# A two-layer gated transformer kernel: layer 0's bias on TensorE without a meeting of the engines, weight scales among the updates, four of sixteen product splits on GpSimd

## The chip, the core and the metric

The kernel is written for one core of a Trainium2 chip and launched once. Its five engines (TensorE or PE, VectorE or DVE, ScalarE or ACT, GpSimd or POOL, SyncE or SP, which only starts transfers here) each run their own list of instructions in the order in which the program writes them, and meet only at semaphores. The metric is the device time of one launch in microseconds, median of several runs.

## What is computed

Sixteen batches of 128 tokens x 128 features pass through two layers, each a gated cross attention on a context of 128 tokens and a gated feed-forward part. Cut to what matters here:

```python
# layer 0, cross attention: enc = layernorm(x), ctx = ctx_1024
Sim   = (enc @ w1)[:, :, None] + (ctx @ w2)[:, None, :] + einsum('bid,bjd->bij', enc * w3, ctx) + b_sim
hq    = einsum('bij,bjd->bid', softmax(Sim, axis=2), ctx)
hc    = einsum('bi,bid->bd', softmax(max(Sim, axis=2), axis=1), enc)
feats = concatenate([enc, hq, enc * hq, enc * hc], axis=-1)
x     = x + tanh(g_xattn[0]) * (feats @ W_qv + b_qv)
# layer 0, feed-forward: each pair of batches gets its own weights
g     = mean(relu(layernorm(x) @ gate_w1.T + gate_b1) @ gate_w2.T + gate_b2)
mW1, mW2 = W1 + sum_e g_e TW1[e], W2 + sum_e g_e TW2[e]          # likewise b1, b2
x     = x + tanh(g_ffn[0]) * (gelu(layernorm(x) @ mW1.T + mb1) @ mW2.T + mb2)
# layer 1, cross attention with normalized queries and keys (16 heads of 64), then
# layer 1, feed-forward: 4 groups choose 128 of 512 rows as queries and 64 as keys, attend
# with 8 heads and one null key and value per head, weights w_q, w_kv, w_out, null_kv
```

## The kernel before, in words

**Stages.** Layer 0's cross attention takes the batches in four groups ("flows") of four. A group has two PSUM banks; by `bank[0]` and `bank[1]` of a flow the code means its own two. Per group the work is: mean, variance and norm of x; turns of x and the context; similarities with an added row part; row maximum, exponentials, sums; the attended context; the weights of the mean token (`w_enc`); `project` (three products per batch into the group's second bank); `residual` on VectorE; a second norm; `turn_out` and `gate_hidden` for the gate of the feed-forward part. Then TensorE mixes the expert weights, sixteen updates follow (`up` and `down` on TensorE, gelu on ScalarE, `add_ffn` on VectorE), and after them layer 1 begins: steps -3, -2 and -1 start the first batches and prepare the weights, steps 0 to 15 do the rest in a loop. A step is a list written by hand for each engine: `go(stage, b, part)` does a stage for batch b if there is such a batch, and `at(i, n)` puts something into step n alone. For batch b, `x_...` stages are cross attention and `f_...`, `null_...` and `key...` stages feed-forward.

**Order.** No scheduler moves anything: the order is that of the calls, for each engine apart. The orders of layer 0's stages are the long lists of calls per engine.

**The bias** `b_qv` is loaded broadcast to 128 partitions. GpSimd multiplies it with the gate (`shift_row`, L455) and adds it to x of each group in `shifted` (L471), one 128x512 addition per group; `residual` waits for that (`a_shift`). SyncE loads it and the projection weights W_qv on the semaphore `ld_sim`, which ScalarE's queue also raises by the loads of w_sim and b_sim; the first two groups' contexts follow behind these on ScalarE's queue.

**The meeting.** `meet` (L316 to 319) stands at the end of layer 0's cross attention in all five lists: each engine drains, adds 1 to `phase` and waits for 5.

**Weight products.** Layer 1's feed-forward uses the products wq x wkv (`wqk`) and wo x wvo (`wvo`) in two f16 parts. Twenty "turns" n, numbered 0 to 19, go through banks 4 to 7 (bank 4 + n % 4): turns 0 to 3 transpose w_out, 4 to 11 are wqk, 12 to 19 wvo. `turn` (L1604) and `turn_pair` (L1618) are TensorE's part. ScalarE's `kept` (L681 and 684) writes the transposed weights or, scaled by a power of two, the high f16 half of a product; VectorE's `kept` (L1116) takes the scaled product once more, subtracts the high half and writes the low half. The scale comes from maxima over the weights: `column` (L1072) makes one per weight on VectorE, `spread_weights` (L1091 to 1093) and `spread_max_weights` on TensorE (L1655) bring it to all partitions, `weight_scales` (L1100 to 1110) forms the powers. Beside these stand the small transposes of the gate weights and null tokens (`turn_small`, L1624 and 1626, `kept_small` on VectorE, L1123 to 1132) and the null parts (`turn_key_parts`, `turn_value_parts`, 16 products each at L1634, then `turn_null_keys` and `turn_null_values`), all in the preparation, mostly in step -2.

GpSimd's other work there: `inverse_root` (L449), the split of the projection weights into halves (L499 and 501), the context halves per batch (`context`, L507), and one half of each batch's products of attention weights (`x_weights`, L516).

## Time and profile before

| | |
|---|---|
| median of 3 runs (lowest to highest) | 692.91 us (692.54 to 695.84) |
| the profiled execution: its time | 693.13 us |
| its span in the trace | 691.1 us |
| TensorE busy / VectorE / ScalarE / GpSimd | 92% / 85% / 78% / 27% |
| granted TensorE clock over the span, full speed being 1 | 0.972 |

The span is what the trace covers; 2.0 us of the execution lie outside it. A busy share is an average over stages that have different limits, so it doesn't say which engine sets the pace of a stage. In the page's table of 40 slices (17.3 us each) VectorE shows 8 and 9 tenths in the second and third, that is in layer 0's cross attention, where TensorE shows 8 and 8; TensorE is at 9 in the fifth to eighth, the mixing and the updates. In the ninth, 138 to 155 us, TensorE shows 7 tenths and VectorE 9. From the twelfth slice on TensorE is at 9 nearly everywhere. The granted clock is at 8 tenths in the second slice and at 7 in the tenth and eleventh, 155 to 190 us.

In a timeline a row begins with its start in us from the span's start, its length, the engine and the line; a row with x4 stands for four instructions in a row, and its length goes from the first start to the last end. In brackets stands how long the engine had been idle before it and what released it. PEclk in a table of windows is the granted clock: 1.00 is 2.4 GHz and 0.50 is 1.2 GHz.

### The profile page before, as it was taken

What the parts mean: (1) busy time and instruction counts of PE and PEld (TensorE: products, weight loads), DVE (VectorE), ACT (ScalarE), POOL (GpSimd) and SP (SyncE); (2) the same over time, 40 slices, a digit from 0 to 9 for tenths busy, and PEclk for the clock granted to TensorE, in tenths of its full rate; (3) what the DMA queues carried; (4) which work ended last, traced back from release to release, by engine and by line L of the source; (5) the groups of instructions that cost most, each with busy time, mean ns of one, the idle gap of its engine ahead of it and who ended that gap; (6) DMA issues with size and microseconds to landing.
All of it is one profiled execution on the core that took longest, in us unless ns stands there. A gap on an engine that the chain in (4) does not pass through costs nothing.

```text
span 691.1 us, 18144 instructions
## 1 busy us (share of the span) xinstructions
PE 634.1 (92%) x6335; PEld 493.3 (71%) x6335; DVE 587.3 (85%) x1813; ACT 540.4 (78%) x1914; POOL 185.8 (27%) x214
## 2 busy tenths in 40 slices
PE   3886999976798999999999999999999999999977
PEld 2874888754575777676777777776767777777746
DVE  5894767795789999999999999999999999989673
ACT  5557366476488988988888989889888989898845
POOL 3441028302121322224041313222240413131211
PEclk9899999997799999999999999999999999999999
DMA  6653052000000000000000000000000000000000
GB/s 158 156 124 112 2 161 84 1 2 1 1 2 1 3 5 0 4 0 3 4 0 4 0 4 0 4 0 4 4 0 4 0 4 0 4 0 5 5 1 9
DMA packets 13637, 15.11 MB, mean 22 GB/s; under 512 B 2178, under 2 KB 10779, under 8 KB 13348
## 3 DMA queue, kind: packets, MB, share of 16 engines
q1 hardware_dynamic: 11716, 14.16, 7.8%
q10 hardware_dynamic: 1888, 0.53, 0.3%
q8 instruction: 19, 0.31, 0.2%
q14 instruction: 14, 0.11, 0.1%
HBM read 13.64 MB, written 1.05 MB: 21 GB/s over the span
## 4 chain that ended last, share of the span: by engine, by line
PE 77%; DVE 8%; ACT 6%; issue 5%; DMA 1%; POOL 1%; ACTq 0%; POOLq 0%; DVEq 0%
PE bank L1830 8%; PE bank L1798 7%; PE bank L1787 6%; PE bank L1661 5%; PE bank L1662 5%; PE bank L1663 5%; PE bank L1714 5%; PE bank L1816 5%; PE bank L1728 4%; PE bank L1735 4%; PE bank L1721 4%; PE bank L1697 2%; PE bank L1748 2%; PE bank L1564 2%; PE bank L1707 2%
## 5 line engine op out<-in xcount | busy, mean ns | idle before, releaser
L516 POOL TENSOR_TENSOR merge_region<-merge_region,late_region 128x512 f32<-128x512 f32 x64 | 71.7, 1120 | 106.4 <-DVE late_region L1236 106.4
L716 ACT ACTIVATE merge_region<-bank,late_region 128x128 f32<-128x128 f32 x256 | 89.8, 391 | 0.1
L765 ACT ACTIVATE early_region<-bank,late_region 128x64 f32<-128x64 f32 x256 | 76.5, 336 | 0.1
L531 POOL TENSOR_TENSOR early_region<-early_region,late_region 128x512 f32<-128x512 f32 x32 | 34.4, 1076 | 148.9 <-DVE late_region L1345 148.9
L1830 PEld LDWEIGHTS bank<-expert_region,early_region 128*128 128x128 f32 x512 | 62.9, 192 | 4.7 <-ACT early_region L783 0.9
L1830 PE MATMUL bank<-expert_region,early_region 128*128 128x128 f32 x512 | 64.0, 275 | 0.4 <-ACT early_region L783 0.4
L1798 PE MATMUL bank<-expert_region,w1n 128*128 128x512 f32 x128 | 63.8, 603 | 0.0
L449 POOL TENSOR_TENSOR late_region<-late_region,minus_half 128x1 f32<-128x1 f32 (+1 forms) x40 | 26.2, 654 | 135.5 <-DVE late_region L1169 117.6
L716 ACT ACTIVATION_READ_ACCUMULATOR merge_region<-bank,late_region 128x1 f32 x256 | 59.3, 232 | 0.0
L765 ACT ACTIVATION_READ_ACCUMULATOR early_region<-bank,late_region 128x1 f32 x256 | 58.9, 230 | 0.0
L1721 PEld LDWEIGHTS bank<-ident,merge_region 128*128 128x128 f32 x256 | 32.2, 143 | 31.4 <-issue 24.2
L1231 DVE TENSOR_REDUCE late_region<-bank 128x4 f32<-128x512 f32 x64 | 43.6, 680 | 7.7 <-PE bank L1714 6.5
L1787 PE MATMUL bank<-wvo,merge_region 128*64 128x512 f16 x384 | 48.0, 387 | 0.0
L1661 PE MATMUL bank<-merge_region,wqk 128*128 128x64 f16 x512 | 47.8, 195 | 0.0
L1662 PE MATMUL bank<-merge_region,wqk 128*128 128x64 f16 x512 | 47.8, 195 | 0.0
L1663 PE MATMUL bank<-merge_region,wqk 128*128 128x64 f16 x512 | 47.8, 195 | 0.0
L1661 PEld LDWEIGHTS bank<-merge_region,wqk 128*128 128x128 f16 x512 | 45.9, 99 | 0.4 <-DVE merge_region L1293 0.3
L1662 PEld LDWEIGHTS bank<-merge_region,wqk 128*128 128x128 f16 x512 | 45.8, 99 | 0.2
L1663 PEld LDWEIGHTS bank<-merge_region,wqk 128*128 128x128 f16 x512 | 45.8, 99 | 0.0
L696 ACT ACTIVATE merge_region<-bank 128x512 f32<-128x512 f32 x64 | 39.0, 612 | 7.9 <-PE bank L1663 7.7
L757 ACT ACTIVATE expert_region<-bank,late_region 128x512 f32<-128x512 f32 x64 | 43.0, 691 | 1.7 <-PE bank L1787 0.9
L1198 DVE TENSOR_REDUCE late_region<-merge_region 128x8 f32<-128x512 f32 x64 | 42.5, 683 | 2.0 <-ACT merge_region L696 0.3
(326 smaller groups left out, 1884.3 us busy)
## 6 DMA issues: line engine op xcount, KB each, us to landing
expert_region<-in_L_ffn_TW SPq DMA_DIRECT2D x4, 1024.0 KB
x_all<-in_x SPq DMA_DIRECT2D x4, 256.0 KB, 6.3
expert_region<-in_L_ffn_w_out SPq DMA_DIRECT2D x1, 1024.0 KB, 15.2
out_x<-w1n SPq DMA_DIRECT2D x16, 64.0 KB, 1.5
early_region<-in_ctx SPq DMA_DIRECT2D x2, 256.0 KB, 10.3
early_region<-in_ctx ACTq DMA_DIRECT2D x2, 256.0 KB, 9.5
wq<-in_L_xattn_Wq SPq DMA_DIRECT2D x1, 512.0 KB
wk<-in_L_xattn_Wk SPq DMA_DIRECT2D x1, 512.0 KB
```

The costliest lines, as they stand in the source:

```text
L516: nc.gpsimd.tensor_tensor(part, part, rinv[:, 4 * j:4 * j + 4].unsqueeze(2).to_broadcast([P, 4, S]), ALU.mult).then_inc(t["x_pn"].sem, 1)
L716: ins = nc.scalar.activation(Pm[:, 4 * j + h, :], bank[S_BANK[j]][:, h * S:(h + 1) * S], ACT.Exp, bias=nmx[:, 4 * j + h:4 * j + h + 1], ac ...
L757: nc.scalar.activation(vo[:, 4 * g:4 * g + 4, :], bank[VO_BANK[g]][:, :].rearrange("p (c d) -> p c d", c=4), ACT.Copy, scale=kvs[:, g:g + ...
L765: ins = nc.scalar.activation(P2[:, g, at], bank[T_BANK[g]][:, at], ACT.Exp, bias=nm2[:, g, h:h + 1], accum_out=den[:, g, h:h + 1])
L1231: nc.vector.reduce_max(nmx[:, 4 * j:4 * j + 4], bank[S_BANK[j]][:, :].rearrange("p (h s) -> p h s", h=4), AX.X, negate=True).then_inc(t["x ...
L1661: mm(out, s_hi, m_lo, start=True, stop=False)
L1662: mm(out, s_hi, m_hi, start=False, stop=False)
L1663: return mm(out, s_lo, m_hi, start=False, stop=True)
L1721: ins = tr(bank[PT_BANK[j]][:, h * S:(h + 1) * S], Pm[:, 4 * j + h, :], ident[:, :])
L1787: ins = mm(bank[VO_BANK[g]][half, :], xsel2[:, tok, g, :], wvo[:, part, at:at + 4, :], start=(n == 0), stop=(n == 2))
L1798: mm(bank[T_BANK[g]][:, :], xT2, xw[:, GH * g:GH * (g + 1), :], start=True, stop=True).then_inc(r["r_S"].sem, 1)
L1830: ins = mm(y_out_ps, PT2[:, 4 * F8_ORDER[n] + c, :], vo[:, 4 * F8_ORDER[n] + c, :], start=(n + c == 0), stop=False)
```

## The change

Layer 0's cross attention: the bias becomes a product of a row of ones with the bias row that opens each group's accumulation; `shift_row`, `shifted` and the wait for them go; the bias row is loaded to one partition, on the new semaphore `ld_out` that it shares with W_qv; ScalarE's queue loads the contexts ahead of w_sim and b_sim. `meet` goes; TensorE waits for the gate sums (`a_hsum`) and for the transposed gate weights instead. All engines' lists of layer 0 are written in another order.

Updates and preparation: the small transposes and copies come before the first update; `column(3)`, `spread_weights`, the three products of `spread_max_weights` and `weight_scales` stand among the last updates. The turns get new numbers: wqk is 0 to 7, the transposes 8 to 11, wvo 12 to 19. Of the sixteen products, numbers 3, 7, 14 and 17 (`POOL_TURNS`) are written by ScalarE in f32 to a scratch area, and GpSimd casts the high half from it and subtracts for the low half; `lows(n)` counts the low halves that VectorE has made up to turn n. The null parts move from step -2 to step -1. The core of the diff:

```diff
+POOL_TURNS = (3, 7, 14, 17)
...
+        def lows(n):
+            return 4 + sum(1 for t in range(n + 1) if (t < 2 * G or t >= 3 * G) and t not in POOL_TURNS)
...
-            load(bqv, b_qv.partition_broadcast(P), ld_sim)
-            load(wqv, W_qv.rearrange("(c p) o -> p c o", p=P), ld_sim)
+            load(bqv[0:1, :], b_qv.rearrange("(u d) -> u d", u=1), ld_out)
+            load(wqv, W_qv.rearrange("(c p) o -> p c o", p=P), ld_out)
...
+            def turn_parts(i, n):
+                pool.wait_ge(prep_ev_act.sem, n + 1)
+                nc.gpsimd.tensor_copy(prep_to(n, 0), scaled_turns[i]).then_inc(pool_hi.sem, 1)
+                pool.wait_ge(pool_hi.sem, i + 1)
+                nc.gpsimd.tensor_tensor(prep_to(n, 1), scaled_turns[i], prep_to(n, 0), ALU.subtract).then_inc(pool_lo.sem, 1)
...
             def residual(g):
...
-                dve.wait_ge(a["a_shift"].sem, g + 1)
...
+            kept_small()
             for b in range(B - NS):
                 add_ffn(b, b % NS)
...
+            column(3, wo_nat.rearrange("p g f -> p (g f)"))
             add_ffn(B - NS, 0)
-            column(3, wo_nat.rearrange("p g f -> p (g f)"))
-            for s in range(1, NS):
-                add_ffn(B - NS + s, s)
...
+            spread_weights()
+            add_ffn(B - NS + 1, 1)
+            add_ffn(B - NS + 2, 2)
+            weight_scales()
+            add_ffn(B - NS + 3, 3)
...
+                if at(i, -3):
+                    kept(0, 1, 2, 4, 5, 6)
...
                 if at(i, -2):
-                    weight_scales(), kept(4, 5, 6, 7)
+                    kept(12, 13)
...
             def project(g):
...
+                mm(by_batch(w.bank[1]), ones_row, bqv[0:1, :].unsqueeze(1).to_broadcast([1, GB, D]), start=True, stop=False)
                 for q in range(GB):
                     to = w.bank[1][:, q * S:(q + 1) * S]
-                    mm(to, w.hqT[:, q, :], wqv[:, 1, :], start=True, stop=False)
+                    mm(to, w.hqT[:, q, :], wqv[:, 1, :], start=False, stop=False)
...
-            meet(pe)
+            pe.wait_ge(a["a_hsum"].sem, B // GB)
+            pe.wait_ge(prep_ev.sem, 4)
...
             for b in range(B):
+                if b == 2:
+                    pe.wait_ge(m["m_b1"].sem, 2)
...
+                if b == B - 3:
+                    spread_max_weights()
...
                 if at(i, 0):
-                    pe.wait_ge(prep_ev.sem, 4 + 4 * G + 5)
+                    pe.wait_ge(prep_ev.sem, lows(TURNS - 1) + 5)
+                    pe.wait_ge(pool_lo.sem, len(POOL_TURNS))
...
+                if at(i, -1):
+                    turn_value_parts()
+                    turn_key_parts()
...
                 if at(i, -2):
-                    turn_pair(12), turn_pair(14), turn_pair(16), turn_pair(18), turn_small(), turn_key_parts(), turn_value_parts()
+                    turn_pair(18)
```

Layer 0 on VectorE from the third norm to the row maxima; L913, L929, L934, L940 and L946 are the norm, `weigh`, the row maximum, `spread_max` and the inverse sums. Before:

```order
L913 TENSOR_SCALAR merge_region<-x_all,late_region 128x128 x8
L929 TENSOR_SCALAR merge_region<-merge_region,wsim 128x512
L934 TENSOR_REDUCE late_region<-bank0 128x4
L929 TENSOR_SCALAR merge_region<-merge_region,wsim 128x512 x2
L934 TENSOR_REDUCE late_region<-bank2 128x4
L946 RECIPROCAL late_region<-late_region 128x4
L940 SCALAR_TENSOR_TENSOR late_region<-bank1,bsim,late_region 128x4
L941 COPY merge_region<-late_region 128x512
L934 TENSOR_REDUCE late_region<-bank4 128x4
L934 TENSOR_REDUCE late_region<-bank6 128x4
L940 SCALAR_TENSOR_TENSOR late_region<-bank3,bsim,late_region 128x4
```

and in the changed kernel, where the same stages are L915, L931, L936, L942 and L948:

```order
L915 TENSOR_SCALAR merge_region<-x_all,late_region 128x128 x8
L903 TENSOR_SCALAR late_region<-late_region 128x4
L931 TENSOR_SCALAR merge_region<-merge_region,wsim 128x512 x2
L915 TENSOR_SCALAR merge_region<-x_all,late_region 128x128 x4
L931 TENSOR_SCALAR merge_region<-merge_region,wsim 128x512
L936 TENSOR_REDUCE late_region<-bank0 128x4
L936 TENSOR_REDUCE late_region<-bank2 128x4
L942 SCALAR_TENSOR_TENSOR late_region<-bank1,bsim,late_region 128x4
L943 COPY merge_region<-late_region 128x512
L942 SCALAR_TENSOR_TENSOR late_region<-bank3,bsim,late_region 128x4
L943 COPY merge_region<-late_region 128x512
```

The row maxima of groups 0 and 1 now follow each other, and two spreads of them stand ahead of the inverse sums.

VectorE at the end of the updates, before. L1044 is `add_ffn`, L1072 `column`, L1166 to 1185 the centring of batch 0 and 1, L1100 the beginning of the scales:

```order
L1044 SCALAR_TENSOR_TENSOR x_all,tot_a<-bank6,gates,x_all 128x128
L1044 SCALAR_TENSOR_TENSOR x_all,tot_a<-bank7,gates,x_all 128x128
L1356 SCALAR_TENSOR_TENSOR head_scales<-head_scales 128x1
L1166 SCALAR_TENSOR_TENSOR w1n<-tot_a,x_all 128x128
L1167 SCALAR_TENSOR_TENSOR w2n,late_region<-w1n 128x128
L1169 TENSOR_SCALAR late_region<-late_region 128x1
L1091 TENSOR_TENSOR w_small<-w_small 128x1
L1092 COPY merge_region<-w_small 128x128
L1093 COPY merge_region<-w_small 128x256
L1185 TENSOR_SCALAR merge_region<-w1n,late_region 128x128
L1166 SCALAR_TENSOR_TENSOR w1n<-tot_a,x_all 128x128
L1167 SCALAR_TENSOR_TENSOR w2n,late_region<-w1n 128x128
```

and in the changed kernel, where these are L1046, L1074, L1178 to 1197 and L1088, L1136 is the low half of a product and L1079 to 1081 is `spread_weights`:

```order
L1074 TENSOR_REDUCE w_small<-expert_region 128x1
L1046 SCALAR_TENSOR_TENSOR x_all,tot_a<-bank4,gates,x_all 128x128
L1079 TENSOR_TENSOR w_small<-w_small 128x1
L1080 COPY merge_w_region<-w_small 128x128
L1081 COPY merge_w_region<-w_small 128x256
L1046 SCALAR_TENSOR_TENSOR x_all,tot_a<-bank5,gates,x_all 128x128
L1046 SCALAR_TENSOR_TENSOR x_all,tot_a<-bank6,gates,x_all 128x128
L1088 TENSOR_REDUCE w_small<-bank0 128x3
```

The maximum of the last weight and the three rows of `spread_weights` stand ahead of the fourteenth update's addition, the scales ahead of the sixteenth; the centring follows six low halves further down.

VectorE ahead of batch 0's roots, before (L1198 sums of squares, L1206 to 1212 the roots, L1123 to 1132 the small copies):

```order
L1116 SCALAR_TENSOR_TENSOR wvo<-bank4,w_small,wvo 128x512
L1116 SCALAR_TENSOR_TENSOR wvo<-bank5,w_small,wvo 128x512
L1116 SCALAR_TENSOR_TENSOR wvo<-bank6,w_small,wvo 128x512
L1116 SCALAR_TENSOR_TENSOR wvo<-bank7,w_small,wvo 128x512
L1206 TENSOR_TENSOR late_region<-late_region,eps_qk 128x32
L1208 TENSOR_SCALAR late_region<-late_region 128x32
L1209 TENSOR_SCALAR late_region<-late_region 128x32
L1210 TENSOR_TENSOR late_region<-late_region 128x32
L1211 SCALAR_TENSOR_TENSOR late_region<-late_region 128x32
L1212 SCALAR_TENSOR_TENSOR late_region<-late_region 128x32
L1123 COPY wrT<-bank4 128x8
```

and in the changed kernel, where the sums are L1210 and the roots L1218 to 1224:

```order
L1201 TENSOR_TENSOR merge_region<-bank1,merge_region 128x128
L1210 TENSOR_REDUCE late_region<-merge_region 128x8 x2
L1136 SCALAR_TENSOR_TENSOR wvo<-bank7,w_small,wvo 128x512
L1136 SCALAR_TENSOR_TENSOR wvo<-bank4,w_small,wvo 128x512
L1210 TENSOR_REDUCE late_region<-merge_region 128x8 x2
L1218 TENSOR_TENSOR late_region<-late_region,eps_qk 128x32
L1220 TENSOR_SCALAR late_region<-late_region 128x32
L1221 TENSOR_SCALAR late_region<-late_region 128x32
L1222 TENSOR_TENSOR late_region<-late_region 128x32
L1223 SCALAR_TENSOR_TENSOR late_region<-late_region 128x32
L1224 SCALAR_TENSOR_TENSOR late_region<-late_region 128x32
```

Two low halves of wvo instead of four stand between the last sums, the small copies are gone from behind the first root, and the remaining low halves come later.

On GpSimd a cast and a subtraction (`turn_parts`) now stand ahead of each of the first two context copies, the third pair at the beginning of step -1, and the fourth in step -1 behind batch 0's four products of attention weights.

## Rows read from the trace of the kernel before

**Rows 1.** Timeline of layer 0: start us, us, engine, line, operation, count

```profile
16.23 5.28 DVE L913 TENSOR_SCALAR merge_region<-x_all,late_region 128x128 f32<-128x128 f32 x8
16.93 2.50 POOL L471 TENSOR_TENSOR x_all<-x_all,late_region 128x512 f32<-128x512 f32 x2
...
53.21 1.11 DVE L913 TENSOR_SCALAR merge_region<-x_all,late_region 128x128 f32<-128x128 f32 x4
```

**Rows 2.** Windows of layer 0: stretch, us, PE, PEld, DVE, ACT, POOL busy, PEclk, DMA, GB/s

```profile
20.00:24.00 4.00, 2.65 (x15) 2.43 (x13) 3.93 (x7) 1.86 (x7) 2.36 (x2) 0.68 0.25 61
24.00:28.00 4.00, 4.00 (x19) 4.00 (x20) 1.83 (x4) 1.85 (x12) 1.01 (x1) 0.50 0.76 187
```

**Rows 3.** Timeline at the end of layer 0

```profile
66.40 0.44 ACT L637 ACTIVATE merge_region<-bank,gb 128x128 f32<-128x128 f32 x1
67.01 0.21 PE L1536 MATMUL bank<-hsum,gw2T 128*8 128x16 f32 x2 [1.70 <-ACTq L318]
```

**Rows 4.** Timeline of the scales and the first and last weight products

```profile
138.60 0.55 DVE L1100 TENSOR_REDUCE w_small<-bank 128x3 f32<-128x384 f32 x1
...
140.55 2.42 ACT L684 ACTIVATE wqk<-bank,w_small 128x512 f16<-128x512 f32 x4 [2.19 <-PE bank L1618]
...
152.42 2.73 DVE L1116 SCALAR_TENSOR_TENSOR wvo<-bank,w_small,wvo 128x512 f16<-128x512 f32 x4
```

**Rows 5.** Timeline of batch 0's roots, the null products and the first values

```profile
155.06 0.18 DVE L1206 TENSOR_TENSOR late_region<-late_region,eps_qk 128x32 f32<-128x32 f32 x1
...
156.40 0.17 DVE L1123 COPY wrT<-bank 128x8 f32<-128x8 f32 x1
...
157.76 0.20 DVE L1210 TENSOR_TENSOR late_region<-late_region 128x32 f32<-128x32 f32 x1
157.78 1.94 PE L1634 MATMUL bank<-expert_region,merge_region 128*32 128x128 f32 x32 [4.18 <-DVE nvd L1132]
...
159.13 0.69 DVE L1221 TENSOR_TENSOR merge_region<-bank,late_region 128x512 f32<-128x512 f32 x1
...
161.36 0.39 PE L1661 MATMUL bank<-wk,merge_region 128*128 128x512 f16 x1
```

**Rows 6.** Timeline of TensorE in layer 0's last projection and the gate products

```profile
52.07 0.49 PE L1489 MATMUL bank<-attn_region,merge_region 128*128 128x128 f32 x2 [0.72 <-DVE merge_region L968]
...
54.85 0.60 PE L1496 MATMUL bank<-ident,merge_region 128*128 128x128 f32 x4
...
57.67 1.96 PE L1502 MATMUL bank<-early_region,gw1T 128*128 128x512 f32 x4 [0.52 <-ACT gw2T L623]
```

**Rows 7.** DMA view, 54 to 56 us

```profile
DMA packets 16, 0.26 MB, mean 131 GB/s; under 512 B 0, under 2 KB 0, under 8 KB 0
```

**Rows 8.** Timeline of two equal copies on VectorE in layer 0

```profile
27.05 1.26 DVE L941 COPY merge_region<-late_region 128x512 f32<-128x512 f32 x1
...
30.06 0.43 DVE L941 COPY merge_region<-late_region 128x512 f32<-128x512 f32 x1
```

**Rows 9.** Timeline at the end of the updates

```profile
129.93 2.28 DVE L1072 TENSOR_REDUCE w_small<-expert_region 128x1 f32<-128x2048 f32 x1
...
137.54 0.94 PE L1655 MATMUL bank<-ident,merge_region 128*128 128x128 f32 x6
```

**Rows 10.** Timeline of GpSimd's split of the projection weights

```profile
114.71 1.04 POOL L499 TENSOR_TENSOR merge_w_region<-value_region,p_small 128x512 f32<-128x512 f32 x1 [0.90 <-ACT value_region L667]
...
115.83 1.16 POOL L501 TENSOR_TENSOR value_region<-merge_w_region,value_region 128x512 f16<-128x512 f32 x1
```

**Rows 11.** Windows of 1 us around the norms (columns as in rows 2)

```profile
157.00:158.00 1.00, 0.22 (x5) 0.20 (x9) 0.92 (x7) 0.00 (x0) 0.00 (x0) 0.50 0.00 0
163.00:164.00 1.00, 0.95 (x8) 0.46 (x6) 0.00 (x0) 1.00 (x3) 0.00 (x0) 1.00 0.00 0
173.00:174.00 1.00, 1.00 (x6) 0.65 (x5) 0.98 (x1) 0.82 (x3) 0.93 (x1) 0.50 0.00 0
```

**Rows 12.** Timeline of TensorE where batch 0's weights are turned

```profile
169.80 0.66 PE L1721 MATMUL bank<-ident,merge_region 128*128 128x128 f32 x4 [2.49 <-POOL merge_region L516]
```

313 lines of the change are left out of this document (166 added, 147 removed).

## The prediction, made before the changed kernel was run

> **What bounds the kernel now.** The program runs through five stages: layer 0's cross attention (0 to 67 us of the span), the mixing of the expert weights (to 92), the sixteen feed-forward updates (to 135.7), the preparation of layer 1's weight products together with the first pieces of batch 0 (to about 197), and a loop over the batches. The change leaves the mixing's own work and the loop's body alone, so I read the two outer stages that it touches, each by what ends last in it.
>
> In layer 0 I took the chain of waits, the table of 4 us windows and the timeline. From 16 to 57 us the chain runs through VectorE. It is nearly always busy there, but not always with work. The four normalizations of a group take 1.11 us alone; the eight of groups 2 and 3 take 5.28 us, while GpSimd adds the bias row to the residual beside them (2.50 us for its first two of four) [rows 1]. From 24 to 28 us VectorE works 1.83 of 4 us, as it waits for TensorE, which is at half clock [rows 2]. At the end ScalarE carries the chain to its last gate activation (66.40, 0.44 long), and TensorE goes on at 67.01 [rows 3].
>
> In the preparation I followed VectorE and TensorE side by side. The scales end when ScalarE can write the first scaled product, at 140.55; VectorE's sixteen low halves end at 155.1 (the last four take 2.73 us); only then come batch 0's roots, from 155.06, with small copies in their middle from 156.40, and the first norm at 159.13. TensorE, idle 4.18 us before, runs the null products from 157.78 and reaches batch 0's values at 161.36, after the norms they need [rows 4, 5].
>
> **The change part by part.** The sum is made against the profiled execution: 693.13 us, of which 691.1 are its span. The median of the runs shown is 692.91, so the difference is noise.
>
> Layer 0, the bias. GpSimd loses the row of shifts and the four 128x512 additions. What VectorE gets back is 5.28 - 2 x 1.11 = 3.1 us [rows 1]; it is all on the path, since VectorE has no gap from 16.2 to 21.5. TensorE gains four products of one row against 512 columns. Two f32 products of 128x512 took 1.96 us [rows 6], so one is 0.9 us, four 3.6 us. They stand in front of each projection. I take 0 for them: a projection of one group takes 52.07 to 54.85, 2.8 us [rows 6], with the bias 3.7, and VectorE, which has residual, mean weights, sums and norms to do for each group, should still pace that part. If TensorE paces, they cost up to 3.6 us. Below zero they can't go, as nothing is saved on TensorE.
>
> Layer 0, the order. Two groups' similarities now follow each other on TensorE ahead of the third group's turn, and VectorE takes both row maxima in a row, so the 4.00 - 1.83 = 2.2 us in which it stood from 24 to 28 us should go [rows 2]. Between nothing and 2.2 I take 2.2: TensorE has the whole stretch from 16 us on to get ahead, and no later step of VectorE waits for less. What is late next is a group's exponentials. The context loads of ScalarE's queue go ahead of the similarity weights' load; context comes a little sooner, the weights later, and they are needed only for the first products with them, after the first turn. I put that at nothing, plus or minus 0.5.
>
> The meeting. ScalarE's last activation ends at 66.84 and TensorE starts at 67.01 [rows 3], so the meeting of all engines costs 0.2 us at most. I take 0.1. What is late next is the expert weights' load: its large packets (16 of 16 KB) still flow in 54 to 56 us [rows 7], and the mixing, now 2.2 us behind the first gate product, would want them at about 64. The cover is thick enough for this gain, and not for twice as much.
>
> Sum for layer 0: -3.1 - 2.2 - 0.1 = -5.4. Ends: -1.5 (TensorE paces) and -8 (VectorE also loses its waits beside GpSimd's other products, as in [rows 8]).
>
> Updates and scales. The small transposes and the copies of the gate weights go ahead of the first update; TensorE waits for ScalarE's activation there, and VectorE idles in every update. Nothing. The maximum of the last weight (2.28 us) and the three spread products go among the last four updates [rows 9]. A row of six that holds the three lasts 0.94 us on TensorE [rows 9], so I take 0.6 for them on the engine that is the bound there, and a wait of some 0.4 for VectorE: the updates end 1.0 us later. The scales' chain of small operations (138.60 to 140.55, 2.0 us [rows 4]) starts when the fifteenth update is added, by my estimate at 135.3, and ends at 137.3. With 1.0 us for the first pair of products, the first scaled product can be written at 138.3 instead of 140.55.
>
> From there to the first norm: 159.13 - 140.55 = 18.6 us before [rows 4, 5]. Four low halves leave VectorE: (2.73 - 0.74) / 3 = 0.66 us each, 2.6 in all [rows 4]. The small copies leave: 157.76 - 156.40 = 1.4. Batch 0's and 1's centring, that stood before the scales, now falls behind the first six low halves: an estimate of +2.0 for some eight small operations with a root of GpSimd between. A turn of the output weights now waits for low halves as well as for copies: an estimate of +0.6. So 17.2 us, and the norm starts at 155.5: -3.6. What the conversions on GpSimd could add is rival B.
>
> GpSimd's part: a cast and a subtraction of 128x512 each. The trace has no such cast; a product of that size took 1.04 us and a subtraction that writes f16 took 1.16 [rows 10]; between half the first and 1.2 I take 1.04, so 2.2 per turn. The first two lie ahead of batch 0's and batch 1's context copies, which are wanted only by the keys of those batches, behind the turns on TensorE. The third and fourth lie behind a context copy and behind batch 0's weights; the first reader is step 0, some 20 us on. Nothing on the path. If the cover went, each turn would add its 2.2 us.
>
> TensorE at the norms. Before, the values started at 161.36, 1.5 us after the norm and its follower were done, held by the null products [rows 5]. Now these are in step -1, and the values can start behind the first norm (155.5 + 0.7): up to -5.2 by here. But TensorE stands idle ahead of it for over 4 us as before, and after such idling the granted clock is 0.50 (157 to 158 us, the lower of its two levels, 1.2 GHz), while at 163 to 164 it is 1.00 again [rows 11]; before, the null products stood in that slow stretch, and now values and turns do: an estimate of 2.0 us back, as what took 3.4 us from the values to the scores in the trace stands half in it. -3.2 at the first scores. In step -1 TensorE was idle 2.49 us ahead of the weights' turns at 169.80 [rows 12], and the clock was 0.50 again at 173 to 174 [rows 11]; the null products (two of 1.9 us) now fill that gap, while ScalarE's exponentials end the stretch anyway, so the slow stretch should go: -1.2, half of the 2.5 us or so that it lasts. Sum for this stage, with the later updates in it: -4.4; ends -2 and -6.
>
> **Total:** 693.1 - 5.4 - 4.4 = **683.3 us**.
>
> **The rivals.** A. TensorE paces layer 0: projections and bias take 3.7 us a group, and some of them run at 0.50. For it: VectorE is relieved by 3.1 us while TensorE gets 3.6 more. Against: TensorE has gaps before each projection. Then layer 0 gives 0 to -1.5, the slow stretches stay, and the time is 693.1 - 0.6 - 2.5 = 690.
>
> B. GpSimd holds VectorE. A copy on VectorE of 0.43 us took 1.26 beside a GpSimd product [rows 8], so VectorE operations do wait for GpSimd. The new conversions on GpSimd run beside the centring in step -2; two holds of 1.1 us give 685.5. The Trainium skill, SBUF — State Buffer, section "Who interferes with whom", states that VectorE and GpSimd share a port pair as an exclusive lock: whoever starts first keeps it for a whole instruction, and a VectorE instruction is exposed if it has two SBUF inputs or runs in a two-port mode. By that rule the low halves, with one input in PSUM, are free of it and the centring is not; the copy's row agrees.
>
> C. The clock stays full through the norms and VectorE gets all its stalls back: -8 and -6: 679.
>
> D. Slower. All four projections fall into a half-clock stretch. From about 33 us (an estimate) four groups of 2 x 3.7 us, with 4.5 us for what stands between them, end at 67, where the last projection now ends at 54.85 [rows 6]: 12 us later than before. With -4.4 after it: 701. It decides from the point where TensorE's part exceeds 22 us. For it: half clock in 24 to 28 us [rows 2]. Against: the last projection ran in 2.8 us.
>
> E. The change does not do what it says: GpSimd's halves come too late and step 0 waits. They have the whole of step -1; I give it nothing.
>
> **How the numbers follow.** Forecast 0.57; A 0.13; B 0.12; C 0.14; D 0.04. A measurement of this kernel can tell 0.5%, 3.5 us, from no change. Forecast, B and C are faster by more, and a quarter of A: 0.86. Within 0.5%: 0.10. Slower: 0.04. The range takes in B, most of C and of A, and the ends of the terms (-3.5 to -14): 678 to 690.5.
>
> **What would show it.** Right: the first gate product near 61.5 instead of 67.01; normalizations in fours of 1.1 us; the first scaled product 7.5 to 8 us earlier than 140.55; the first norm some 9 us earlier than 159.13; no half clock where the weights of batch 0 are turned. Wrong: a residual that waits for TensorE, a long wait for the expert weights at the mixing, or centring of over 1 us beside GpSimd's conversions.

## The result, and the profile after

| | before | changed |
|---|---|---|
| median of 18 runs each, us | 694.12 | 690.74 |
| lowest to highest, us | 690.9 to 697.18 | 687.93 to 691.96 |
| ratio (95% interval) | | 0.9941 (0.9929 to 0.9953) |
| span of the profiled execution, us | 691.1 | 688.4 |

The change makes the kernel 0.6% faster, 3.4 us by the medians and 2.7 us by the two profiled spans. The forecast was 9.8 us, and the range ended at 690.5, just under the median. The two traces can be laid side by side at six marks, and the differences add up to that of the spans.

| stage, between marks that both traces have | before, us | changed, us | difference | forecast |
|---|---|---|---|---|
| start to the first gate product (67.01; 63.54) | 67.01 | 63.54 | -3.47 | -5.4 |
| to the last up-projection (129.55; 130.88) | 62.54 | 67.34 | **+4.80** | 0 |
| to the first scaled product (140.55; 139.50) | 11.00 | 8.62 | -2.38 | -2.25 |
| to the first norm of batch 0 (159.13; 157.52) | 18.58 | 18.02 | -0.56 | -1.35 |
| to its first scores (164.72; 162.97) | 5.59 | 5.45 | -0.14 | +0.4 |
| to the first product of the keys' choice in step -1 (193.86; 191.28) | 29.14 | 28.31 | -0.83 | -1.2 |
| to the end of the span | 497.24 | 497.12 | -0.12 | 0 |
| sum | | | -2.70 | -9.8 |

Four stages went the way of the forecast, one of them nearly by its size. The stage of the mixing and the updates, which the forecast held to be untouched, took back 4.8 us. It is the updates alone: the mixing, from the first gate product to the first up-projection, took 25.18 us where it had taken 25.22, and from the first up-projection to the last it is now 42.16 us instead of 37.32. In the page of the changed kernel the busy shares tell nothing of it; the row of the granted clock does, with an 8 in the seventh slice, 103 to 120 us, where before there was a 9.

```profile
PE 635.9 (92%) x6343; PEld 493.8 (72%) x6343; DVE 584.1 (85%) x1809; ACT 540.9 (79%) x1914; POOL 188.5 (27%) x218
...
PEclk9999998998899999999999999999999999999999
```

**Layer 0.** These are VectorE's rows there: the norms (L915) and three of the four first pieces of the residuals (L981).

```profile
13.64 2.35 DVE L915 TENSOR_SCALAR merge_region<-x_all,late_region 128x128 f32<-128x128 f32 x8
...
44.63 0.35 DVE L981 SCALAR_TENSOR_TENSOR x_all<-bank,gates,x_all 128x128 f32<-128x128 f32 x1 [0.96 <-PE bank L1507]
48.50 0.35 DVE L981 SCALAR_TENSOR_TENSOR x_all<-bank,gates,x_all 128x128 f32<-128x128 f32 x1 [1.38 <-PE bank L1507]
52.42 0.35 DVE L981 SCALAR_TENSOR_TENSOR x_all<-bank,gates,x_all 128x128 f32<-128x128 f32 x1 [0.27 <-PE bank L1507]
```

The eight norms of [rows 1] take 2.35 us instead of 5.28, nearly the 2.2 of the forecast. But the residuals now wait for TensorE, the line in brackets. TensorE's rows, and the window of 44 to 48 us with its columns as in [rows 2], say why:

```profile
44.46 1.12 PE L1502 MATMUL bank<-attn_region,late_region 1*128 1x512 f32 x2
...
48.39 1.12 PE L1502 MATMUL bank<-attn_region,late_region 1*128 1x512 f32 x2
...
63.54 0.21 PE L1553 MATMUL bank<-hsum,gw2T 128*8 128x16 f32 x2 [1.68 <-ACT merge_region L640]
```

```profile
44.00:48.00 4.00, 4.00 (x29) 3.12 (x29) 2.46 (x14) 0.92 (x5) 0.80 (x1) 1.00 0.52 115
```

TensorE is busy in all of the 4.00 us and VectorE in 2.46. The products of the bias (L1502; 1.05 us from one row's start to the next instruction's) lie in an unbroken row of work.

**The updates.** VectorE at the first update of the changed kernel: L1108 and L1111 are the last of the small copies, L1046 is the first update's addition, L1014 to 1016 the staging of the fifth batch's weights.

```profile
94.75 0.42 DVE L1108 COPY wkr<-wrT 128x512 f32<-128x512 f32 x1
95.09 1.19 DVE L1111 COPY nvd<-nvT 64x16 f32<-64x16 f32 x2
96.30 0.35 DVE L1046 SCALAR_TENSOR_TENSOR x_all<-bank,gates,x_all 128x128 f32<-128x128 f32 x1
...
96.57 1.36 DVE L1014 COPY early_region<-merge_region 128x512 f32<-128x512 f32 x1
97.78 1.03 DVE L1015 COPY narrow<-gT 9x128 f32<-9x128 f32 x1
98.74 0.15 DVE L1016 COPY mb_st<-mb 128x4 f32<-128x4 f32 x1
```

GpSimd beside it, with the splits of the projection weights:

```profile
95.20 1.04 POOL L488 TENSOR_TENSOR merge_w_region<-wq,p_small 128x512 f32<-128x512 f32 x1 [37.96 <-ACT attn_region L670]
96.32 1.15 POOL L490 TENSOR_TENSOR attn_region<-merge_w_region,attn_region 128x512 f16<-128x512 f32 x1
97.55 1.18 POOL L488 TENSOR_TENSOR merge_w_region<-wq,p_small 128x512 f32<-128x512 f32 x1
```

And TensorE, which wants the staged weights for its next up-projection (L1588), with the granted clock (third number from the end) of the window behind it:

```profile
96.08 0.70 PE L1596 MATMUL bank<-tb,narrow 9*128 9x128 f32 x2
98.94 1.16 PE L1588 MATMUL bank<-early_region 128*128 128x128 f32 x8 [2.16 <-DVE mb_st L1016]
...
102.42 2.08 PE L1588 MATMUL bank<-early_region 128*128 128x128 f32 x8
```

```profile
100.00:104.00 4.00, 4.00 (x18) 3.54 (x18) 2.03 (x7) 1.75 (x5) 1.89 (x2) 0.50 1.04 338
```

The small copies begin at 94.29, behind the projection scales, and the first update's addition can only follow at 96.30. By then GpSimd is at its splits, and each copy of VectorE stretches beside them: two of 64x16 take 1.19 us, the staging copy 1.36, the narrow one 1.03. TensorE stands 2.16 us, and then works at 0.50, so that an up-projection takes 2.08 us instead of 1.16. An update takes 2.62 us at full clock, so this up-projection was due at 94.10 + 2.62 = 96.72 and is 2.22 us late; the two updates that begin with it take 7.93 us (98.94 to 106.87) instead of 5.24, another 2.69. Together that is 4.9.

**The preparation.** VectorE's rows: six low halves in two rows (L1136), batch 0's norm (L1197), batch 1's centring (L1178), and the first key norm (L1233); and GpSimd's second conversion (L525, L527).

```profile
143.60 2.07 DVE L1136 SCALAR_TENSOR_TENSOR wqk<-bank,w_small,wqk 128x512 f16<-128x512 f32 x3 [1.31 <-ACT wqk L688]
...
147.05 0.60 DVE L1197 TENSOR_SCALAR merge_region<-w1n,late_region 128x128 f32<-128x128 f32 x1 [0.67 <-POOL late_region L453]
147.69 1.27 DVE L1178 SCALAR_TENSOR_TENSOR w1n<-tot_a,x_all 128x128 f32<-128x128 f32 x1
...
157.52 0.69 DVE L1233 TENSOR_TENSOR merge_region<-bank,late_region 128x512 f32<-128x512 f32 x1
```

```profile
146.96 0.61 POOL L525 CAST wqk<-early_region 128x512 f16<-128x512 f32 x1
147.65 1.16 POOL L527 TENSOR_TENSOR wqk<-early_region,wqk 128x512 f16<-128x512 f32 x1
```

The conversions cost 0.61 and 1.16 us on GpSimd, less than the 2.2 taken. Batch 1's centring, 0.28 us elsewhere, takes 1.27 beside them.

### The profile page after: what moved, and what is told of

Its sections match the earlier page's. It is cut to its first block, busy times and chain, and to the rows that moved or that the text cites. A ratio compares the mean times of both kernels' runs of the same rounds, so it can differ in the third digit from the quotient of the medians.

```text
span 688.4 us, 18155 instructions
## 1 busy us (share of the span) xinstructions
PE 635.9 (92%) x6343; PEld 493.8 (72%) x6343; DVE 584.1 (85%) x1809; ACT 540.9 (79%) x1914; POOL 188.5 (27%) x218
## 3 DMA queue, kind: packets, MB, share of 16 engines
HBM read 13.57 MB, written 1.05 MB: 21 GB/s over the span
## 4 chain that ended last, share of the span: by engine, by line
PE 79%; DVE 9%; issue 5%; ACT 5%; DMA 1%; POOL 1%; POOLq 0%; SPq 0%; DVEq 0%
PE bank L1857 8%; PE bank L1825 7%; PE bank L1814 5%; PE bank L1688 5%; PE bank L1741 5%; PE bank L1690 5%; PE bank L1689 5%; PE bank L1843 5%; PE bank L1755 4%; PE bank L1748 4%; PE bank L1762 4%; PE bank L1724 3%; PE bank L1581 2%; PE bank L1775 2%; PE bank L1734 2%
## 5 line engine op out<-in xcount | busy, mean ns | idle before, releaser
L1688 PE MATMUL bank<-merge_region,wqk 128*128 128x64 f16 x512 | 47.3, 194 | 0.0
L1689 PE MATMUL bank<-merge_region,wqk 128*128 128x64 f16 x512 | 47.3, 194 | 0.0
L1690 PE MATMUL bank<-merge_region,wqk 128*128 128x64 f16 x512 | 47.3, 194 | 0.0
L1210 DVE TENSOR_REDUCE late_region<-merge_region 128x8 f32<-128x512 f32 x64 | 42.4, 682 | 1.6
```

Of the source, the lines that this page charges most:

```text
L1688: mm(out, s_hi, m_lo, start=True, stop=False)
L1689: mm(out, s_hi, m_hi, start=False, stop=False)
L1690: return mm(out, s_lo, m_hi, start=False, stop=True)
```

## The experiments

All are the changed kernel with one edit, if nothing else is said, and each was compared with the kernel before on its chip; medians are of 5 to 13 runs, and the kernel before measured 694.9 to 695.4 us beside them. The changed kernel's 690.74 is what they stand against. That median comes from a comparison of its own, in which the kernel before measured 694.12, about 1 us less than here, and the intervals of the runs reach 1.3 to 3.0 us to either side. So differences of 4 to 5 us are clear of the noise, those of about 2 us only just, and those near 1 us can't be told from none by the medians; for these the marks in the traces carry the reading.

**1. The small copies elsewhere.** The transposes go into bank 3 ahead of the first up-projection, and the copies into a gap of VectorE of 3.1 us ahead of the scales.

```diff
-        small_bank = bank[6][:, 0:P]
+        small_bank = bank[3][:, 0:P]
...
             stage_weights(NS - 1, NS - 1)
+            kept_small()
             projection_scales()
...
-            kept_small()
             for b in range(B - NS):
```

> The changed kernel, with the small transposes put ahead of the first up-projection (into bank 3) and VectorE's small copies in its gap of 3.1 us ahead of the projection scales, where GpSimd does nothing yet. Theory 1: the copies of 2.0 us pushed the staging of the fifth update's weights into GpSimd's splits, TensorE waited 2.16 us and then ran at half clock; that goes, and the kernel is 4.9 us faster than the changed one (about 685.8 against 690.7). Rival: the staging collides with the splits wherever the copies stand, since the splits begin when the scales do; then it is within 1 us of the changed kernel.

685.86 us, 4.9 less than the changed kernel; 0.9864 of the time before (0.9833 to 0.9895). The copies and the staging in this run, and TensorE's up-projection:

```profile
90.47 0.36 DVE L1083 COPY nvd<-nvT 64x16 f32<-64x16 f32 x2
...
95.38 0.62 DVE L1014 COPY early_region<-merge_region 128x512 f32<-128x512 f32 x1
95.84 0.20 DVE L1015 COPY narrow<-gT 9x128 f32<-9x128 f32 x1
```

```profile
97.32 1.16 PE L1589 MATMUL bank<-early_region 128*128 128x128 f32 x8
```

The same two copies take 0.36 us, the staging 0.62 and 0.20, and there is no bracket behind the up-projection: TensorE doesn't wait. The updates take 37.02 us.

**2. The splits later, the copies left.** GpSimd's first split waits for the staging.

```diff
                 if n:
                     pool.wait_ge(split_lo.sem, n)
+                else:
+                    pool.wait_ge(f["f_st"].sem, f["f_st"](NS, 1))
```

> The changed kernel with the copies left where they are, but GpSimd's first split waits until the fifth update's weights are staged. Theory 1: without GpSimd beside them the copies take about 1.1 us and the staging about 0.9, so it ends at 96.7, just when TensorE wants it (96.72): up to 4.9 us faster, at least 3. Rival (the 2.0 us of copies are late enough by themselves): TensorE still waits about 1 us and falls to half clock, so 0 to 2 us faster. Rival 2: the later splits come too late for step -3's projections: then slower.

686.55 us, 4.2 less. VectorE's staging and GpSimd's first split:

```profile
95.14 0.60 DVE L1016 COPY early_region<-merge_region 128x512 f32<-128x512 f32 x1
95.59 0.20 DVE L1017 COPY narrow<-gT 9x128 f32<-9x128 f32 x1
```

```profile
95.94 1.04 POOL L490 TENSOR_TENSOR merge_w_region<-wq,p_small 128x512 f32<-128x512 f32 x1 [39.22 <-DVE mb_st L1018]
```

The updates take 38.34 us. A later wait of TensorE is left, 1.01 us at 121.22, and the clock stayed at 1.00 behind it.

Either mend alone removes the stall. All six other experiments that leave copies and splits where the change put them have it again, with a wait of 2.14 to 2.16 us and 42.2 to 42.4 us for the updates; the five with the copies moved (1, 8, 9, 10 and 12) take 37.0. So neither the 2.0 us of copies nor GpSimd's splits cost it by themselves: the copies push the staging under the splits, and there it takes three times as long. Before the change the staging ended at 98.79 and the first split began at 98.78; the place had no room for anything.

**3. The centring in VectorE's gap.**

```diff
                 if at(i, -3):
+                    x_centre(0)
                     kept(0, 1, 2, 4, 5, 6)
```

> The changed kernel with batch 0's centring put ahead of the first six low halves, where VectorE waits 1.65 us for ScalarE. Theory: the centring stands on the path in the changed kernel (0.7 us of work, 0.67 us of waiting for the root); it goes into the gap, and the first norm comes 1.0 to 1.4 us earlier, the kernel is as much faster. Rival (TensorE's turns pace the stage, VectorE does not): no change, within 0.3 us.

690.12 us, 0.6 less, under what was expected and not to be told from none. The wait for the root is gone, but VectorE then waits 0.77 and 0.39 us for ScalarE's high halves of wvo; from the first scaled product to the first norm it is 17.68 us instead of 18.02. So ScalarE paces a part of this stage, and ScalarE in its turn waits 0.45 and 0.20 us for TensorE's products. That is part of what the rival has.

**4. Without the bias product.**

```diff
-                mm(by_batch(w.bank[1]), ones_row, bqv[0:1, :].unsqueeze(1).to_broadcast([1, GB, D]), start=True, stop=False)
...
-                    mm(to, w.hqT[:, q, :], wqv[:, 1, :], start=False, stop=False)
+                    mm(to, w.hqT[:, q, :], wqv[:, 1, :], start=True, stop=False)
```

> The changed kernel without the product of ones and bias (the bias is left out of the result). Theory A: TensorE paces layer 0 from 37.8 to 53 us, where three such products of 1.05 us lie in one unbroken row; without them the mixing starts 2.6 us earlier (the residuals wait 0.96, 1.38 and 0.27 us for TensorE) or up to 3.1. Theory V, that of the prediction: VectorE paces, no change within 0.5 us.

The first gate product comes at 61.87 instead of 63.54, so the four products cost some 1.67 us there; 0.17 of it lies ahead of them, as the first projection already starts that much sooner.

```profile
61.87 0.21 PE L1552 MATMUL bank<-hsum,gw2T 128*8 128x16 f32 x2 [1.68 <-ACT merge_region L640]
```

```profile
52.00:56.00 4.00, 4.00 (x13) 2.10 (x12) 2.31 (x9) 2.98 (x15) 1.01 (x1) 0.61 0.50 123
```

The median, 689.52 (684.48 to 694.15), is only 1.2 less, and the runs lie further apart than those of the changed kernel. TensorE, with gaps between the projections, was granted 0.61 from 52 to 56 us, where the changed kernel has 1.00; but that kernel has 0.68 from 36 to 40 us, where this run has 1.00, so each has one such stretch in layer 0. Behind the gate product the mixing took 26.35 us instead of 25.18, which gives back 1.17 of the 1.67.

**5. The scales behind the updates.**

```diff
             add_ffn(B - NS, 0)
-            spread_weights()
             add_ffn(B - NS + 1, 1)
             add_ffn(B - NS + 2, 2)
-            weight_scales()
             add_ffn(B - NS + 3, 3)
+            spread_weights()
+            weight_scales()
```

> The changed kernel with the spread of the maxima, its three products and the scales behind the last update, as before the change (the maximum of the last weight stays where the change has it). By the prediction's own step the first scaled product comes 2.25 us later (139.50 to 141.7), and the kernel is as much slower, about 693. Rival: TensorE's first pair waits anyway for the last updates' banks and ScalarE's, so only the chain of small operations counts and it is under 1 us.

695.4 us, 4.7 more: twice the forecast's 2.25. TensorE ahead of its first pair:

```profile
137.74 0.94 PE L1617 MATMUL bank<-ident,merge_w_region 128*128 128x128 f32 x6 [1.25 <-DVE merge_w_region L1081]
140.64 3.79 PE L1656 MATMUL bank<-expert_region 64*128 64x128 f32 x32 [1.96 <-issue]
```

The row of 32 products, 2.06 us at full clock, takes 3.79. The first scaled product comes 12.37 us behind the last up-projection instead of 8.62, and the first norm 19.32 us behind that instead of 18.02. In the new order of turns nothing stands ahead of the first pair, while before the transposes of wo filled that time. So the two parts of the change need each other, and the undoing of one costs more than it brought.

**6. All low halves on VectorE.**

```diff
-POOL_TURNS = (3, 7, 14, 17)
+POOL_TURNS = ()
...
-                    kept(0, 1, 2, 4, 5, 6)
+                    kept(0, 1, 2, 3, 4, 5, 6, 7)
```

> The changed kernel with all sixteen low halves on VectorE, none on GpSimd. The prediction took 2.6 us for the four that leave VectorE (0.66 each), so the first norm would come 2.6 us later, if nothing is held by GpSimd in the changed kernel. Theory B (GpSimd's conversions hold the centring: 1.27 instead of 0.29 us, 0.60 instead of 0.29, and the root behind them is late by 0.67): 1.9 us of that is given back, and the kernel is 0.7 us slower than the changed one, about 691.4.

690.44 us: no difference from the changed kernel that can be measured. VectorE's rows answer to those above one by one:

```profile
143.58 2.73 DVE L1128 SCALAR_TENSOR_TENSOR wqk<-bank,w_small,wqk 128x512 f16<-128x512 f32 x4 [0.65 <-ACT wqk L680]
...
147.69 0.28 DVE L1189 TENSOR_SCALAR merge_region<-w1n,late_region 128x128 f32<-128x128 f32 x1 [0.66 <-POOL late_region L453]
148.01 0.29 DVE L1170 SCALAR_TENSOR_TENSOR w1n<-tot_a,x_all 128x128 f32<-128x128 f32 x1
...
157.56 0.69 DVE L1225 TENSOR_TENSOR merge_region<-bank,late_region 128x512 f32<-128x512 f32 x1
```

The first norm comes 18.08 us behind the first scaled product, against 18.02. Of the four halves (0.66 us each) one fills time in which VectorE waits for ScalarE anyhow: that wait is 0.65 us instead of 1.31. One lies behind the norm. The other two cost 1.3 us, and the conversions' hold on the centring, which is gone, cost as much: 1.27 - 0.29 + 0.60 - 0.28 = 1.3. The wait for the root (0.66) is there with and without the conversions, so that part of the expectation was wrong.

**7. Layer 0's old order**, with the bias on TensorE and no meeting: the four lists of calls as before.

> The changed kernel with the order of layer 0's stages of before on all engines; the bias stays on TensorE, without a meeting. The prediction took 2.2 us for the order: then the first gate product comes at 65.7 instead of 63.54 us and the kernel is 2.2 us slower than the changed one. Rival: with the bias on TensorE the old order stands no worse (VectorE's stalls beside GpSimd's additions were the whole gain): within 0.5 us. Rival 2: the bias products fall into a half-clock stretch of TensorE, over 3 us slower.

```profile
65.74 0.22 PE L1553 MATMUL bank<-hsum,gw2T 128*8 128x16 f32 x2 [1.67 <-ACT merge_region L640]
```

65.74 - 63.54 = 2.20 us, as much as the forecast's term for the order; the median is 692.5, 1.8 more. By the rest, bias and meeting together brought 67.01 - 65.74 = 1.3 us.

But the 2.20 us are not the wait from which the forecast took its 2.2. VectorE's wait for the second row maximum, in the kernel before and in this run, and this run's window of 24 to 28 us (columns as in [rows 2]):

```profile
26.14 0.69 DVE L934 TENSOR_REDUCE late_region<-bank 128x4 f32<-128x512 f32 x1 [2.17 <-PE bank L1460]
```

```profile
21.83 0.69 DVE L936 TENSOR_REDUCE late_region<-bank 128x4 f32<-128x512 f32 x1 [0.45 <-PE bank L1471]
```

```profile
24.00:28.00 4.00, 3.86 (x34) 3.54 (x34) 3.93 (x11) 2.98 (x18) 1.59 (x2) 1.00 0.82 183
```

With the old order the wait is down to 0.45 us all the same, VectorE works 3.93 of the 4.00 us, and the clock is full there, where it was at 0.50 before. These are single traces, and whether the moved bias or the state of the clock in this run did that isn't shown; the new order wasn't needed for it. What the order brings shows at the first projection, in this run and in the changed kernel:

```profile
35.98 1.09 PE L1502 MATMUL bank<-attn_region,late_region 1*128 1x512 f32 x2 [2.01 <-POOL merge_region L474]
```

```profile
32.70 1.12 PE L1502 MATMUL bank<-attn_region,late_region 1*128 1x512 f32 x2 [1.38 <-DVE merge_region L972]
```

In the old order TensorE waits there for a product that GpSimd makes, and starts 3.28 us later; at the gate product 2.20 us of it are left.

**8 to 10. Both mends, twice, and the first once more.** The edits of 1 and 3.

> The two mends together, on the changed kernel: the small transposes and copies ahead of the projection scales, and batch 0's centring in VectorE's gap ahead of the first low halves. Alone they measured 4.9 and 0.6 us, in different stages; if they add, 685.2 us. Rival: the centring's gain is under what the half-clock stretches behind it take back, then 685.9.

688.97 us (685.35 to 690.64), where 685.2 was expected. From the first gate product on the profiled run was the quickest so far (123.48 us to the product of the keys' choice, against 127.74 in the changed kernel and 125.45 in experiment 1), but it reached that gate product only at 65.97. The similarities of the first two groups (16 products) tell why, in this run and in the changed kernel's:

```profile
19.14 3.76 PE L1474 MATMUL bank<-value_region,merge_region 128*128 128x128 f32 x16
```

```profile
18.57 2.03 PE L1471 MATMUL bank<-value_region,merge_region 128*128 128x128 f32 x16
```

The code is the same up to there; TensorE was still at half its rate. So both were run again, on one chip.

> The kernel of the first mend (small transposes and copies ahead of the projection scales) once more, beside the one with both mends on the same chip: 685.9 us as before, if its first measure holds.

> Both mends once more on the same chip as the first alone. In its profile the stretch behind the first gate product was 2.0 us shorter than with the first mend alone (123.48 against 125.45 to the same product of step -1), but layer 0 was 2.5 us longer, as TensorE's full clock came at 22.7 instead of 18 us. Theory: the start of layer 0 differs from run to run for every kernel, so the two are equal within 1 us, near 686. Rival: the second mend itself makes it slower, 689 again.

685.93 us (0.9862, 0.9824 to 0.9901) with the first mend and 685.97 us (0.988, 0.9837 to 0.9923) with both. The first mend holds; the second adds nothing that can be measured. In the profile of run 9 the full clock came late, at 22.7 us, and its first gate product at 65.82; in that of run 10 it was there by 17.8, and the gate product came at 62.75. It is not the mend that decides this: the first mend alone reached the gate product at 62.69 in experiment 1 and at 65.82 here, both together at 65.97 and at 62.75.

**11. The null products back in step -2**, with their blocks and the last two low halves.

```diff
                 go(sums, i + 2, 0, 1)
+                if at(i, -2):
+                    kept(18, 19)
                 go(roots, i + 2, 0)
+                if at(i, -2):
+                    kept_null_blocks()
...
-                    turn_pair(18)
+                    turn_pair(18), turn_key_parts(), turn_value_parts()
```

> The changed kernel with the null products, their blocks and the last two low halves back in step -2, ahead of batch 0's norms, as before the change. The prediction took 3.2 us at the first scores and 1.2 us in step -1 for the move, less the work moved: up to 4.4 us slower. Theory: VectorE's two low halves (1.4 us) and blocks (0.85) come ahead of the norms again and the null products of 3.8 us fill TensorE's idle 3.76 us, so the first scores come 2 us later, of which step -1 gives 0.8 back: 1.2 us slower.

693.07 us, 2.3 more. The profiled execution was the slowest of its runs (698.25 us), with the full clock late in layer 0, so it is read for this stage alone. In it TensorE stands 3.84 us for the blocks and reaches the values at 164.58, 22.4 us behind this run's first scaled product (142.16); in the changed kernel it is 158.27 - 139.50 = 18.8.

```profile
161.00 1.94 PE L1663 MATMUL bank<-expert_region,merge_region 128*32 128x128 f32 x32 [3.84 <-DVE merge_region L1144]
...
164.58 0.61 PE L1685 MATMUL bank<-wk,merge_region 128*128 128x512 f16 x1
```

From the first scaled product to the keys' choice this trace takes 56.86 us where the changed kernel takes 51.78, 5.1 more, while the median holds 2.3; where the difference lies isn't shown.

**12. A cheap bias product**, on both mends: two rows of f16 instead of one of f32. The bias that it adds isn't the reference's, so it is read for its time alone.

```diff
-        ones_row = scalars(D)[0:1, :]
+        ones_row = scalars(D)[0:2, :].bitcast(F16)[:, 0:D]
...
+            nc.gpsimd.tensor_tensor(bias_part, bqv[0:2, :], ident[0:2, 1:2].to_broadcast([2, D]), ALU.mult).then_inc(zeros.sem, 1)
...
+            nc.gpsimd.tensor_copy(bias_halves[:, 0:D], bias_part).then_inc(zeros.sem, 1)
...
+            nc.gpsimd.tensor_tensor(bias_halves[:, D:2 * D], bqv[0:2, :], bias_halves[:, 0:D], ALU.subtract).then_inc(zeros.sem, 1)
```

> Both mends, and the bias product made cheap: the bias row is split into two f16 rows on GpSimd while it waits for the first row sums, and the product has two rows of f16 instead of one of f32, about 0.4 us instead of 1.05 by the f16 products of 128x512 in the same trace (0.38). Theory: TensorE paces the projections, the leaving out of the whole product gave 1.67 us at the first gate product, so this gives 1.0 to 1.3 us against both mends. Rival: TensorE then has gaps, falls to half clock and gives it back, no change.

```profile
32.13 0.38 PE L1516 MATMUL bank<-late_region 2*128 2x512 f16 x1 [1.32 <-DVE merge_region L982]
...
60.48 0.22 PE L1567 MATMUL bank<-hsum,gw2T 128*8 128x16 f32 x2 [1.67 <-ACT merge_region L650]
```

The product takes 0.38 us, and the first gate product comes at 60.48, 2.3 us ahead of run 10's. Yet the median is 686.43, that of run 10 within its spread, and the two profiled executions took 684.2 and 684.92 us, so that of 2.3 us 0.7 was left at the end. The window of 60 to 64 us, here and in run 10:

```profile
60.00:64.00 4.00, 2.84 (x14) 2.65 (x16) 0.91 (x4) 0.43 (x3) 0.00 (x0) 0.55 0.54 196
```

```profile
60.00:64.00 4.00, 2.00 (x11) 1.06 (x11) 0.49 (x3) 2.69 (x16) 0.00 (x0) 1.00 0.49 170
```

TensorE enters the mixing at 0.50: 0.55 over this window, where run 10 has 1.00, while in the next window both are under 0.6. The mixing takes 26.58 us instead of run 10's 25.25, so more than half of what layer 0 gained is given back there. Why the clock went down earlier isn't settled. TensorE had been less busy than in run 10 from 48 to 52 us (2.57 and 4.00) and from 56 to 60 (2.00 and 2.55), and as busy from 52 to 56 (3.37 and 3.25); no run varies this alone.

## Why the prediction was wrong, point by point

**The step that failed** is the sentence on the small transposes and copies: "TensorE waits for ScalarE's activation there, and VectorE idles in every update. Nothing." It cost 4.8 us in the trace and 4.9 by experiment 1, half of the whole forecast. The idle time of VectorE in an update was read rightly, but it lies behind the staging, and the copies stand ahead of it. Who waits for VectorE there (TensorE, for the staging) and what runs beside it (GpSimd's splits, whose start is bound to the scales in the same queue) weren't asked. The rule by which it could have been seen stood in rival B and in [rows 8], but was put to the conversions alone. By the Trainium skill, SBUF — State Buffer, section "Who interferes with whom", VectorE in a two-port mode contends with GpSimd, while an instruction outside these modes with at most one input in SBUF doesn't. The trace agrees, if the copies run in such a mode, which no row tells: the staging copy took 1.36 us beside a split and 0.62 without one (experiment 1), while the addition between the copies, which reads PSUM too, took 0.35 as in the other updates.

**Layer 0**, -5.4 forecast, -3.47 measured. The norms lost their stalls. The term that was mis-sized is the bias product: 0 was taken out of 0 to 3.6, and it costs some 1.67 (experiment 4), as VectorE paces that part no longer. The order is worth 2.20 us where 2.2 was taken, but by luck: the wait of VectorE that it was to remove is gone with the old order too, and its gain comes at the projections (experiment 7). So the sum, 3.1 + 2.2 + 0.1 - 1.7 = 3.7, comes near the 3.47 with one term in it for another reason. Rival A named the cost of the bias and was too dark on the rest. Its time of 690 lies 0.7 us from the median, but that is luck as well: it gives layer 0 0.6 us and knows no loss in the updates. Rival D, a half-clock stretch on the projections, came to half of the products of one projection (0.50 at 36 and 37 us) and not to four.

**The scales**, -2.25 forecast, -2.38 measured, with the products among the updates in it. This step held.

**From the first scaled product to the first norm**, -1.35 forecast, -0.56 measured. The mis-sized term is that of the low halves, 2.6 us taken and none found (experiment 6): one half filled a wait of VectorE for ScalarE, one lies behind the norm, and what the other two free the conversions take by holding the centring for 1.3 us. That is rival B, at the price that it gave in full for one of its two holds (1.27 - 0.29 = 0.98 against 1.1). With the low halves at nothing, the other terms (-1.4, +2.0 and +0.6) would give +1.2, and -0.56 came; so the two estimates for the centring and the turn were too high by some 1.8 us together. What each measured isn't shown.

**Values and step -1.** The values do start right behind the first norm (0.75 us), and the clock is at 0.50 there, as forecast, from 158 to 161 us. Undone, the move costs 2.3 us (experiment 11). In step -1 0.83 us went of 1.2; the clock was at 0.50 there again (168 to 171), so the forecast that this stretch would go was wrong; where in the step the gain came from wasn't tried.

**The signs.** Of those named for a right forecast, the norms in fours of 1.1 us came. The gate product at 63.54 missed 61.5, the first scaled product came 1.05 us earlier and not 7.5 to 8, the first norm 1.6 and not 9, and the half clock stayed. Of those named for a wrong one, two came: residuals that wait for TensorE, and a centring of 1.27 us beside the conversions. None of them pointed at the updates.

The meeting's 0.1 us, and the load of the expert weights that was named as late next, can't be told apart from the other terms in any run here.

## What to carry to other kernels

Work that is moved "into idle time" has a place in a queue, and the idle time usually stands behind something: ask what the next instruction of that engine feeds, how long before it is wanted it ends now, and which engine starts beside it. Here the margin was 0.01 us against GpSimd and 1.5 us against TensorE, and 2 us of small copies cost 4.9 us, while the same copies in a gap that is open on both sides cost nothing. And an engine that is freed of work may find that it was waiting for another one all the time: the four low halves and the bias each shifted a bound and did not remove one.

## What was not expected of the hardware

**An idle of 2.16 us cost 4.9 us.** TensorE's granted clock went to 0.50 after it and stayed there from 100 to 107 us, so the wait was paid twice. The same wait and the same loss stand in all seven profiles that keep the copies there, while behind waits of 0.40 us (in every profile) and of 1.01 us (experiment 2) the clock stayed at 1.00 in the updates. In run 12 a stretch at 0.50 took back more than half of a gain of 2.3 us.

**The start of the clock differs between runs of one kernel.** With the same code for layer 0, TensorE's products stayed at half rate up to 16 to 18 us in some runs and up to 22.7 us in others (2.03 and 3.76 us for the same 16 products), and the first gate product came at 62.7 to 63.5 us or at 65.8 to 66.2. The table of windows shows 1.00 for those slow stretches too, which the length of the products contradicts. The Trainium skill, TensorE: Matmul & The Clock Gate, "Part 1: The HAM clock gate (the "warmup" mystery)", says that the gate watches activity in windows that run on freely and don't start anew with a kernel; the runs agree in that the time of the change varies. A median of five runs may hold more of the one kind or of the other, which would explain experiment 8; of its runs only the profiled one is known to have started late.

**A product of one row costs as much as one of 128.** The bias product of 1x512 in f32 took 1.05 us; two products of 128x512 took 1.96 [rows 6]. In f16 with two rows it took 0.38.
